# Self and cross scores as plain fp32 products, four heads at once, and another split of the PSUM banks

## The chip, the cores and the metric

The kernel runs on one core of one Trainium2 chip. The metric is device time in microseconds (us), lower is better. Engines are named as in the profile: PE is the matmul engine (PEld its loads of the stationary operand), DVE the vector engine, ACT the scalar engine, POOL the GpSimd engine, SP the queue that issues most DMAs.

## The reference

Four transformer layers on x of 4 x 256 x 256 (batch, tokens, width), all in float32, with a context of 4 x 256 x 128. Layer 0 and layer 3 are gated cross attentions to the context (16 heads of 64) with a GELU feed-forward. Layer 1 has a causal self attention with rotary positions, a cross attention to the context and a gated feed-forward with two expert sets chosen by a mask. Layer 2 is a memory attention with one head. The change touches the two attentions of layer 1:

```python
def sdpa(q, k, v, causal):
    scale = 1.0 / np.sqrt(q.shape[-1])
    scores = jnp.einsum('bhqd,bhkd->bhqk', q * scale, k)
    if causal:
        mask = jnp.tril(jnp.ones((q.shape[-2], k.shape[-2]), dtype=bool))
        scores = jnp.where(mask, scores, jnp.finfo(jnp.float32).min)
    p = jax.nn.softmax(scores.astype(jnp.float32), axis=-1).astype(q.dtype)
    return jnp.einsum('bhqk,bhkd->bhqd', p, v)
# self: 16 heads of 16 over 256 tokens, q and k rotated by position, causal
# cross: 16 heads of 8 over 256 tokens of the context, no mask
```

## The kernel before, in words

**Stages.** A loop runs twice; each pass takes two of the four batch elements, called slots, through all layers. A pass goes: x attention of layer 0 and its feed-forward, self attention, cross attention, gated feed-forward, memory attention, x attention of layer 3 and its feed-forward. So each pass has one self stage and one cross stage of 2 x 16 heads, and two x stages of 2 x 16 heads.

**Order.** `schedule()` writes out one list of steps for PE and one for the other engines; each engine goes through its list in order and waits on semaphores. Inside an attention, step i holds the scores of head i, the softmax of head i-1 (`probs`), the turning of the probabilities of head i-4 (`probsT`), and, once in four heads, the value products of four heads that lie 7 steps back (`values`). The two slots follow one another in one stream of 32 heads.

**Per head.** PE makes the scores of two blocks of 128 queries in one PSUM bank. In x and self, DVE adds the mask, writes the result to one of two buffers `masked` and takes the row minimum (L1161); in cross it takes the maximum only (L1167). ACT makes the exponentials (L994). In x DVE divides by the sum (L1180, L1189); in self and cross the division is done after the value products, by a reciprocal of 128 x 256 and a product (L1206 onwards), every eight heads in self and every sixteen in cross. PE transposes the probabilities (L664: four transposes a head, three in self), ACT or DVE copies them out of PSUM (L902, L1175; DVE takes two of eight heads in self and cross), and PE makes the value products (L701 x, L709 self, L715 cross). In self and cross four heads' value products run in four column strips of the array.

**Scores before.** In x two heads of 64 rows run at once in the two row halves of the array, in plain fp32 (L605, `paired_scores`). In self and cross q and k are split into a part rounded to fp32r and the rest, which are stacked along the contraction: q as (high, high, rest, rest), k as (high, rest, high, rest). So one fp32r product of 4 x 16 = 64 rows (self, L627) or 4 x 8 = 32 rows (cross, L635) gives the whole score, one head at a time. The splits are made by DVE: for self in step `rotary` (L1247 to L1262, each of four token tiles a pass), for cross in `ksplit` (L1269, L1273) and `qsplit` (L1288 to L1293). The stacked tiles are turned by PE in step `stackT` (L751, in units of four transposes) and copied out by ACT as fp32r (L902). For self a token tile has four such units, two of q and two of k; for cross each slot has two of k and two of q. In self a stage begins with projections (L726), rotary and `stackT` of four tiles, tile n-1 being turned behind the projections of tile n.

**Banks.** The eight PSUM banks are dealt out in rings: scores four (0 to 3), transposed probabilities three (4 to 6), values one (7), all other products four (4 to 7). Before it writes a score bank, PE waits until the head that used it last has been read: by DVE's mask in x and self, by ACT's exponentials in cross.

**DMAs.** Weights are loaded by SP ahead of their stages; none of these loads is touched.

Of the kernel before, what the change touches and what calls it, by code (L numbers as in the profile page):

```python
# [36 lines left out]
H = 16  # L37
# [15 lines left out]
RINGS = {"scores": (0, 4), "probsT": (4, 3), "values": (7, 1), "others": (4, 4)}  # L53
# [6 lines left out]
def schedule():  # L60
# [163 lines left out]
def fused_layers(  # L224
# [34 lines left out]
    with ExitStack() as ctx:  # L259
# [53 lines left out]
        for s in range(SLOTS):  # L313
# [12 lines left out]
            qs.append(place(f"qs{s}", [P, 8, T], F32R, at=big))  # L326
            ks.append(place(f"ks{s}", [P, 8, T], F32R, at=big + 8 * KB))
            qc.append(place(f"qc{s}", [P, 4, T], F32R, at=big))
            kc.append(place(f"kc{s}", [P, 4, T], F32R))
# [20 lines left out]
        q_tmp = place("q_tmp", [P, 2, H, 4, SD], at=probsT_at)  # L350
        k_tmp = place("k_tmp", [P, 2, H, 2, 2, SD], at=probsT_at + 8 * KB)
        rot_a = place("rot_a", [P, 2, H, SD], at=probs_at)
        rot_b = place("rot_b", [P, 2, H, SD], at=probs_at + 2 * KB)
        kc_tmp = place("kc_tmp", [P, SLOTS, TT * H, 2, 2, CD], at=probsT_at + 8 * KB)

        qc_tmp = [place(f"qc_tmp{s}", [P, TT * H, 4, CD], at=slot_at[s] + 8 * KB) for s in range(SLOTS)]
        qc_raw = [place(f"qc_raw{s}", [P, TT * H, CD], at=slot_at[s] + 12 * KB) for s in range(SLOTS)]
# [121 lines left out]
        split_no = {step: n + 1 for n, step in enumerate(st for st in vector_order if st[0] in ("ksplit", "qsplit"))}  # L479
# [88 lines left out]
        def _(pe):  # L568
# [24 lines left out]
            def paired_scores(phase, s, hd):  # L593

                for a in range(2):
                    wait_scores_bank(head_no(phase, s, hd + a))
                if hd % 4 == 0:

                    wait_drained(pe, ("qproj", phase, s, hd // 4))  # L600
                    wait_drained(pe, ("kproj", phase, s, hd // 4))
                for t in range(TT):
                    for a in range(2):
                        key, r = ("scores", phase, s, hd + a), slice(XD * a, XD * a + XD)
                        last = mm(bank_of(key)[:, wide(t)], qT[s][r, hd // 2, tok(t)], kT[s][r, hd // 2, :],  # L605
                                  start=True, stop=True, tile_position=(XD * a, 0))
                        if t == TT - 1:
                            last.then_inc(filled[unit[key][0]], 1)

            def scores(phase, s, hd):  # L610
                kind = PHASES[phase]
                if kind == "x":
                    if hd % 2 == 0:
                        paired_scores(phase, s, hd)
                    return
# [3 lines left out]
                if kind == "self":  # L619
                    if hd == 0:  # L620
                        for u in range(8):
                            wait_drained(pe, ("stackT", phase, s, u))
                    head = head_of(phase, hd)
                    j, r = head // 2, slice(64 * (head % 2), 64 * (head % 2) + 64)
                    for t in range(TT):
                        n = (t + 1) * P
                        last = mm(S[:, t, 0:n], qs[s][r, j, t * P:(t + 1) * P], ks[s][r, j, 0:n], start=True, stop=True)  # L627
                elif kind == "cross":
                    if hd == 0:
                        for u in range(2 * TT):  # L630
                            wait_drained(pe, ("stackT", phase, s, u))
                    head = head_of(phase, hd)
                    j, r = head // 4, slice(32 * (head % 4), 32 * (head % 4) + 32)
                    for t in range(TT):
                        last = mm(S[:, t, :], qc[s][r, j, t * P:(t + 1) * P], kc[s][r, j, :], start=True, stop=True,  # L635
                                  tile_position=(32 * (head % 4), 0))
                else:
                    wait_drained(pe, ("hT", 3, s, 0))
                    wait_drained(pe, ("mem", 3, s, 0))
                    for t in range(TT):  # L640
                        for k in range(KD):
                            last = mm(S[:, t, :], hT[s][:, 0, k, t * P:(t + 1) * P], kmem[s][:, k, :],
                                      start=(k == 0), stop=(k == KD - 1))
# [110 lines left out]
            with pe.Fori(0, ITERS) as it:  # L754
                for step in matrix_order:
# [75 lines left out]
                    elif kind == "stackT":  # L831
                        if phase == 1:
                            t, u = i // 4, i % 4
                            if u == 0:
# [3 lines left out]
                            if u < 2:  # L838
                                tiles = [q_tmp[:, buf, 8 * u + 2 * j:8 * u + 2 * j + 2, :, :] for j in range(4)]
                            else:  # L840
                                tiles = [k_tmp[:, buf, 8 * (u - 2) + 2 * j:8 * (u - 2) + 2 * j + 2, :, :, :] for j in range(4)]
# [542 lines left out]
```

## Time and profile before

| what | us |
|---|---|
| three runs: median (lowest, highest) | 1055.39 (1053.78, 1061.71) |
| profiled execution: its span (no other time of it is given) | 1056.3 |
| PE busy in the span | 968.7 |
| PEld busy | 722.4 |
| DVE busy | 523.5 |
| ACT busy | 503.1 |
| POOL busy | 37.3 |

How to read it: busy time is the union of the instructions' durations on an engine. Matmuls overlap in the array, so a busy PE is not an array at its peak, and the time between the starts of two instructions says more than the duration of one.
### The profile page before, as it was taken

How to read it: one execution, taken by the hardware profiler on the slowest of the kernel's cores; microseconds unless marked ns; L12 is line 12 of the kernel's file. 1: busy time of each engine (PE TensorE's matmuls, PEld its weight loads, DVE VectorE, ACT ScalarE, POOL GpSimd, SP SyncE). 2: the span in 40 equal slices, each digit the busy share in tenths (PEclk: the TensorE clock that was granted, in tenths of full speed). 3: DMA queues.
4: the chain of work that ended last, by engine and by line, in shares of the span. 5: the costliest groups of instructions: out<-in, count | busy, mean ns of one | idle time of the engine just before them, and what ended most of it. 6: DMA issues, size and time to landing. Idle time of an engine off the chain costs nothing.

```text
span 1056.3 us, 16567 instructions
## 1 busy us (share of the span) xinstructions
PE 968.7 (92%) x5840; PEld 722.4 (68%) x5840; DVE 523.5 (50%) x1861; ACT 503.1 (48%) x1310; POOL 37.3 (4%) x56
## 2 busy tenths in 40 slices
PE   4998999998989999899979989999889899898998
PEld 3765886566658776667856658766666687676676
DVE  2198246576554214594122963466755431148920
ACT  2597213664651024793335962157467210449921
POOL 3000100000000001000000010000000000010000
PEclk9999999697999999999989999998979999999999
DMA  7210313000000020000322003310000000200022
GB/s 238 99 54 2 113 35 133 1 2 1 1 1 1 1 80 1 1 1 2 120 65 81 2 1 120 113 48 2 2 1 2 2 1 0 80 1 1 2 75 75
DMA packets 25398, 41.14 MB, mean 39 GB/s; under 512 B 2496, under 2 KB 18960, under 8 KB 25312
## 3 DMA queue, kind: packets, MB, share of 16 engines
q1 hardware_dynamic: 22656, 33.25, 9.3%
q0 software_dynamic: 912, 3.51, 1.0%
q10 hardware_dynamic: 1744, 3.28, 0.9%
q8 instruction: 50, 0.82, 0.3%
q14 instruction: 36, 0.29, 0.1%
HBM read 38.98 MB, written 1.05 MB: 38 GB/s over the span
## 4 chain that ended last, share of the span: by engine, by line
PE 63%; DVE 23%; issue 7%; ACT 5%; ACTq 1%; POOL 1%; DMA 0%; SPq 0%; DVEq 0%; POOLq 0%
PE bank L726 33%; PE bank L742 10%; DVE masked L1161 8%; PE bank L664 6%; DVE probs L1189 5%; PE bank L715 3%; PE bank L635 3%; PE bank L751 3%; ACT probs L994 2%; PE bank L701 2%; DVE qT L1199 1%; DVE h L1206 1%; PE bank L709 1%; PE bank L627 1%; DVE rsum L1180 1%
## 5 line engine op out<-in xcount | busy, mean ns | idle before, releaser
L994 ACT ACTIVATE probs<-masked,negmax 128x256 f32<-128x256 f32 (+1 forms) x384 | 176.4, 483 | 28.6 <-DVE negmax L1161 28.5
L664 PE MATMUL bank<-ident,probs 128*128 128x128 f32 x976 | 166.7, 299 | 20.4 <-DVE probs L1189 14.5
L664 PEld LDWEIGHTS bank<-ident,probs 128*128 128x128 f32 x976 | 109.1, 147 | 74.4 <-issue 54.7
L902 ACT ACTIVATE probsT<-bank 128x512 f32<-128x512 f32 (+1 forms) x228 | 127.8, 566 | 49.2 <-PE bank L664 48.8
L1161 DVE CUSTOM_DVE_ANT_0 masked<-bank,media 128x256 f32<-128x256 f32 x256 | 97.2, 419 | 64.2 <-PE bank L605 64.2
L726 PE MATMUL bank<-hT,w_gu 128*128 128x256 f32 (+1 forms) x384 | 84.7, 381 | 3.5 <-DVE hT L1143 3.5
L1189 DVE TENSOR_SCALAR probs<-probs,rsum 128x256 f32<-128x256 f32 x256 | 80.9, 358 | 4.6
L726 PEld LDWEIGHTS bank<-hT,w_gu 128*128 128x128 f32 (+1 forms) x384 | 68.0, 179 | 19.1 <-DVE hT L1143 4.0
L605 PE MATMUL bank<-kT,qT 64*128 64x256 f32 x512 | 71.5, 399 | 5.2 <-DVE negmax L1161 4.2
L701 PE MATMUL bank<-probsT,v 128*64 128x256 f32 x512 | 65.4, 400 | 3.4 <-ACT probsT L902 3.4
L1167 DVE TENSOR_REDUCE negmax<-bank 128x2 f32<-128x512 f32 x68 | 45.8, 688 | 45.6 <-PE bank L635 38.1
L1229 DVE SCALAR_TENSOR_TENSOR x<-bank,gates,x 128x512 f32<-128x512 f32 x16 | 12.0, 751 | 113.0 <-PE bank L742 112.9
L726 PE MATMUL bank<-hT,w_q 128*128 128x256 f32 x256 | 57.2, 382 | 5.2 <-ACT hT L935 5.2
L605 PEld LDWEIGHTS bank<-kT,qT 64*128 64x128 f32 x512 | 47.1, 186 | 19.2 <-DVE negmax L1161 15.8
L935 ACT ACTIVATE hT<-bank,gains 128x256 f32<-128x256 f32 x40 | 19.6, 543 | 85.2 <-PE bank L751 85.2
L994 ACT ACTIVATE probs<-bank,negmax 128x256 f32<-128x256 f32 x136 | 56.1, 495 | 4.9 <-DVE negmax L1167 4.8
L726 PEld LDWEIGHTS bank<-hT,w_q 128*128 128x128 f32 x256 | 48.1, 190 | 14.0 <-ACT hT L935 7.8
L742 PE MATMUL bank<-w_o,qT 128*128 128x256 f32 x256 | 57.0, 381 | 0.0
L726 PE MATMUL bank<-hT,w 128*128 128x256 f32 x256 | 56.9, 379 | 0.0
L742 PE MATMUL bank<-w,g_act 128*128 128x256 f32 x256 | 56.2, 379 | 0.0
L742 PEld LDWEIGHTS bank<-w_o,qT 128*128 128x128 f32 x256 | 48.1, 190 | 7.6 <-issue 1.5
L1161 DVE CUSTOM_DVE_ANT_0 masked<-bank,causal 128x128 f32<-128x128 f32 (+1 forms) x128 | 40.2, 355 | 26.2 <-PE bank L627 16.3
(149 smaller groups left out, 1371.2 us busy)
## 6 DMA issues: line engine op xcount, KB each, us to landing
w<-L_W SPq DMA_DIRECT2D x8, 1024.0 KB, 6.5
w_kv<-L_Wkv SPq DMA_DIRECT2D x8, 512.0 KB, 4.7
w_q<-L_Wq SPq DMA_DIRECT2D x4, 1024.0 KB, 7.5
w_o<-L_Wo SPq DMA_DIRECT2D x4, 1024.0 KB, 9.9
w_gu<-L_v_gate SPq DMA_DIRECT2D x2, 688.0 KB, 4.3
w_gu<-L_l_gate SPq DMA_DIRECT2D x2, 688.0 KB, 5.7
w_gu<-L_v_up SPq DMA_DIRECT2D x2, 688.0 KB, 6.9
w_gu<-L_l_up SPq DMA_DIRECT2D x2, 688.0 KB, 8.1
```

The lines of the kernel that those rows point to most:

```text
L605: last = mm(bank_of(key)[:, wide(t)], qT[s][r, hd // 2, tok(t)], kT[s][r, hd // 2, :], start=True, stop=True, tile_position=(XD * a, 0))
L635: last = mm(S[:, t, :], qc[s][r, j, t * P:(t + 1) * P], kc[s][r, j, :], start=True, stop=True, tile_position=(32 * (head % 4), 0))
L664: last = tr(PT[:, at:at + P], probs[:, n % PROBS, t, k * P:(k + 1) * P], ident[:, :])
L701: last = mm(O[XD * (a % 2):XD * (a % 2) + XD, T * (a // 2):T * (a // 2) + T], v[s][:, k, hd * XD:(hd + 1) * XD], pt[:, k * T:(k + 1) * T], ...
L715: last = mm(O[32 * a:32 * a + 32, at:at + T], columns, pt[:, k * T:(k + 1) * T], start=first and at == 0, stop=final and at == T, tile_pos ...
L726: last = mm(bank_of(key)[0:rows, cols], stationary, moving, start=(n == 0), stop=(n == len(terms) - 1))
L742: last = mm(bank_of(key)[:, wide(t)], tiles[:, k, tok(t)], weights, start=(n == 0), stop=(n == len(terms) - 1))
L902: return nc.scalar.activation(dst, src, ACT.Copy, scale=scale)
L994: last = nc.scalar.activation(probs[:, n % PROBS, t, 0:cols], scores, ACT.Exp, bias=negmax[:, n % SMALL, t:t + 1], scale=sign, **summed)
L1161: last = nc.vector.tensor_tensor_reduce(out=masked[:, n % MASKED, t, 0:cols], in0=bank_of(step)[:, t * T:t * T + cols], in1=mask, scale=1. ...
L1167: nc.vector.tensor_reduce(negmax[:, n % SMALL, :], bank_of(step)[:, :].rearrange("p (t k) -> p t k", t=TT), AX_X, ALU.max, negate=True).th ...
L1189: last = ts(p_t, p_t, rsum[:, n % SMALL, t:t + 1], None, ALU.mult)
```

## The change

Self and cross scores become plain fp32 products of 16 and 8 rows. The operands are no longer split: q and k are laid out so that each head stands in the first 16 or 8 of a group of 32 partitions, and four heads that stand in the four groups are multiplied together, each in its own row quarter of the array and into its own score bank. `scores_together` does this for self and cross, and also the pairs of x; for block t of queries it goes through the heads of the group, and PE waits for a head's bank when it comes to that head in block 0. The value products and the order of the steps stay as they are. The rotary step has one addition in two halves in place of the addition, two casts and two subtractions; `ksplit` and `qsplit` keep one operation a token tile. For self a token tile has two units of `stackT` (one of q, one of k) instead of four. Rings: scores five banks (0 to 4), transposed probabilities two (5, 6), values one (7), others three (5 to 7).

```diff
-RINGS = {"scores": (0, 4), "probsT": (4, 3), "values": (7, 1), "others": (4, 4)}
+RINGS = {"scores": (0, 5), "probsT": (5, 2), "values": (7, 1), "others": (5, 3)}
+
+TOGETHER = {"x": 2, "self": 4, "cross": 4}
...
-            run("stackT", 1, s, 4 * t + 4, 4 * t)
+            run("stackT", 1, s, 2 * t + 2, 2 * t)
...
+            def scores_together(phase, s, hd):
+
+
+                kind = PHASES[phase]
+                if kind == "x":
+                    if hd % 4 == 0:
+                        wait_drained(pe, ("qproj", phase, s, hd // 4))
+                        wait_drained(pe, ("kproj", phase, s, hd // 4))
+                elif hd == 0:
+                    for u in range(2 * TT):
+                        wait_drained(pe, ("stackT", phase, s, u))
                 for t in range(TT):
...
+                    for a in range(TOGETHER[kind]):
+                        if t == 0:
+                            wait_scores_bank(head_no(phase, s, hd + a))
+                        key, n = ("scores", phase, s, hd + a), T
+                        if kind == "x":
+                            q, k, j, r, rows = qT[s], kT[s], hd // 2, XD * a, XD
+                        elif kind == "self":
+                            n = (t + 1) * P
+                            q, k, j, r, rows = qs[s], ks[s], (hd + a) // 4, 32 * ((hd + a) % 4), SD
+                        else:
+                            q, k, j, r, rows = qc[s], kc[s], (hd + a) // 4, 32 * ((hd + a) % 4), CD
+                        last = mm(bank_of(key)[:, t * T:t * T + n], q[r:r + rows, j, tok(t)], k[r:r + rows, j, 0:n],
+                                  start=True, stop=True, tile_position=(r, 0))
                         if t == TT - 1:
                             last.then_inc(filled[unit[key][0]], 1)
...
-                        then(tt(rot_a, rot_a, rot_b, ALU.add))
-
-                        q, k = rot_a[:, 0, :, :], rot_a[:, 1, :, :]
-                        q2 = q.unsqueeze(2).to_broadcast([P, H, 2, SD])
-                        copy(q_tmp[:, buf, :, 0:2, :].bitcast(F32R), q2)
-                        k2 = k.unsqueeze(2).to_broadcast([P, H, 2, SD])
-                        then(copy(k_tmp[:, buf, :, :, 0, :].bitcast(F32R), k2))
-                        tt(q_tmp[:, buf, :, 2:4, :], q2, q_tmp[:, buf, :, 0:2, :], ALU.subtract)
-                        tt(k_tmp[:, buf, :, :, 1, :], k2, k_tmp[:, buf, :, :, 0, :], ALU.subtract).then_inc(stack_ready, 1)
+
+                        for c in range(2):
+                            a, b = (r[:, :, :, :].rearrange("p w (g a c) d -> p (w g) a c d", a=4, c=2)[:, :, :, c, :]
+                                    for r in (rot_a, rot_b))
+                            dst = qk_tmp[:, buf, :, :, :].rearrange("p w (g c a) d -> p (w g) c a d", a=4, c=2)[:, :, c, :, 0:SD]
+                            last = tt(dst, a, b, ALU.add)
+                        last.then_inc(stack_ready, 1)
...
-                        flat = bank_of(cq)[:, 0:TT * DC].rearrange("p (h d) -> p h d", d=CD)
-                        ins = ts(qc_raw[s][:, :, :], flat, float(CD) ** -0.5, None, ALU.mult)
-                        ins.then_inc(drained[unit[cq][0]], 1)
-                        wait_drained(dve, cq)
-                        q2 = qc_raw[s][:, :, :].unsqueeze(2).to_broadcast([P, TT * H, 2, CD])
-                        then(copy(qc_tmp[s][:, :, 0:2, :].bitcast(F32R), q2))
-                        tt(qc_tmp[s][:, :, 2:4, :], q2, qc_tmp[s][:, :, 0:2, :], ALU.subtract).then_inc(split_ready, 1)
+                        heads = bank_of(cq)[:, 0:TT * DC].rearrange("p (t a n d) -> p t n a d", t=TT, n=4, d=CD)
+                        for t in range(TT):
+                            last = ts(qc_tmp[s][:, t, :, :, 0:CD], heads[:, t], float(CD) ** -0.5, None, ALU.mult)
+                        last.then_inc(drained[unit[cq][0]], 1)
```

## Rows read from the trace of the kernel before

**Rows 1.** The page: span, busy time of the engines, chain that ended last by engine.

```profile
span 1056.3 us, 16567 instructions
...
PE 968.7 (92%) x5840; PEld 722.4 (68%) x5840; DVE 523.5 (50%) x1861; ACT 503.1 (48%) x1310; POOL 37.3 (4%) x56
...
PE 63%; DVE 23%; issue 7%; ACT 5%; ACTq 1%; POOL 1%; DMA 0%; SPq 0%; DVEq 0%; POOLq 0%
```

**Rows 2.** Windows: stretch, length, busy PE, PEld, DVE, ACT, POOL, PEclk, DMA, GB/s.

```profile
440.00:489.00 49.00, 45.36 (x350) 30.28 (x346) 43.77 (x206) 44.05 (x146) 0.00 (x0) 1.00 0.01 2
187.00:207.00 20.00, 19.71 (x117) 12.26 (x117) 9.77 (x55) 13.58 (x37) 0.00 (x0) 0.57 0.01 2
207.38:227.53 20.15, 20.15 (x209) 13.42 (x208) 17.40 (x76) 14.96 (x42) 0.00 (x0) 1.00 0.01 2
...
255.00:268.65 13.65, 13.65 (x67) 8.73 (x69) 5.98 (x9) 9.28 (x23) 0.00 (x0) 0.51 0.00 1
273.05:296.96 23.91, 23.91 (x229) 15.82 (x232) 15.23 (x23) 18.21 (x46) 0.00 (x0) 1.00 0.01 2
...
712.50:722.20 9.70, 9.70 (x56) 5.99 (x56) 4.70 (x27) 6.56 (x19) 0.00 (x0) 0.50 0.01 3
```

**Rows 3.** Timeline, self at full clock: start, length, instruction, count, idle before and releaser.

```profile
217.38 1.76 DVE L1206 RECIPROCAL h<-bank 128x256 f32<-128x256 f32 x1
...
218.13 0.49 PE L627 MATMUL bank<-ks,qs 64*128 64x128 f32 x2
...
218.56 0.55 PE L664 MATMUL bank<-ident,probs 128*128 128x128 f32 x3
219.03 0.49 PE L627 MATMUL bank<-ks,qs 64*128 64x128 f32 x2
...
220.98 1.49 ACT L994 ACTIVATE probs<-masked,negmax 128x128 f32<-128x128 f32 x4 [2.19 <-DVE negmax L1161]
```

**Rows 4.** Timeline, scores of successive heads at half clock: two in self, two in cross.

```profile
190.84 0.79 PE L627 MATMUL bank<-ks,qs 64*128 64x128 f32 x2
...
192.40 0.79 PE L627 MATMUL bank<-ks,qs 64*128 64x128 f32 x2
...
257.15 0.79 PE L635 MATMUL bank<-kc,qc 32*128 32x256 f32 x2
...
258.92 0.79 PE L635 MATMUL bank<-kc,qc 32*128 32x256 f32 x2
```

**Rows 5.** Timeline, cross at full clock: scores, transposes, values (32 in four rows).

```profile
275.97 0.49 PE L635 MATMUL bank<-kc,qc 32*128 32x256 f32 x2
...
276.40 0.66 PE L664 MATMUL bank<-ident,probs 128*128 128x128 f32 x4
...
276.98 0.50 PE L635 MATMUL bank<-kc,qc 32*128 32x256 f32 x2
...
279.01 0.66 PE L715 MATMUL bank<-probsT,vc 128*32 128x256 f32 x8
...
280.91 0.50 PE L635 MATMUL bank<-kc,qc 32*128 32x256 f32 x2
```

**Rows 6.** Chain of waits: start, length; sixteen transposes of one tile, dense fp32 products.

```profile
165.88 1.75 PE bank L751 x16
...
508.08 10.36 PE bank L726 x48
```

**Rows 7.** Timeline, the last token tile of self before it is turned.

```profile
182.28 1.09 PE L751 MATMUL bank<-ident,q_tmp 128*128 128x128 f32 x8 [0.83 <-DVE k_tmp L1262]
```

**Rows 8.** Timeline, the first scores of x: two pairs of heads.

```profile
49.26 1.60 PEld L605 LDWEIGHTS bank<-kT,qT 64*128 64x128 f32 x16 [0.33 <-issue]
49.26 2.00 PE L605 MATMUL bank<-kT,qT 64*128 64x256 f32 x16
```

**Rows 9.** Timeline, x: a copy of turned probabilities and the next transposes.

```profile
464.83 0.57 ACT L902 ACTIVATE probsT<-bank 128x512 f32<-128x512 f32 x1
...
465.01 0.66 PE L664 MATMUL bank<-ident,probs 128*128 128x128 f32 x4
```

More of the change, by code:

```diff
@@ L618, in scores @@
                 S = bank_of(key)[:, :].rearrange("p (t k) -> p t k", t=TT)
[L619 to L643, printed above, removed]
+                wait_drained(pe, ("hT", 3, s, 0))
+                wait_drained(pe, ("mem", 3, s, 0))
+                for t in range(TT):
+                    for k in range(KD):
+                        last = mm(S[:, t, :], hT[s][:, 0, k, t * P:(t + 1) * P], kmem[s][:, k, :],
+                                  start=(k == 0), stop=(k == KD - 1))
                 last.then_inc(filled[unit[key][0]], 1)
@@ L832, in _ @@
                         if phase == 1:
-                            t, u = i // 4, i % 4
-                            if u == 0:
+                            t, which = i // 2, i % 2
+                            if which == 0:
                                 pe.wait_ge(stack_ready, nth[("rotary", 1, s, t)])
                             buf = (s * TT + t) % 2
[L838 to L841, printed above, removed]
+                            tiles = [qk_tmp[:, buf, which, 4 * j:4 * j + 4, :] for j in range(4)]
                         else:
                             t, which = i % TT, i // TT
-                            if t == 0:
-                                pe.wait_ge(split_ready, split_no[("ksplit", "qsplit")[which], 2, s, 0])
-                            if which == 0:
-                                tiles = [kc_tmp[:, s, H * t + 4 * j:H * t + 4 * j + 4, :, :, :] for j in range(4)]
-                            else:
-                                tiles = [qc_tmp[s][:, H * t + 4 * j:H * t + 4 * j + 4, :, :] for j in range(4)]
+                            if t == 0 and which:
+                                wait_drained(pe, ("cq", 2, s, 0))
+                            elif t == 0:
+                                pe.wait_ge(split_ready, split_no[("ksplit", 2, s, 0)])
+                            tmp = qc_tmp[s] if which else kc_tmp[:, s]
+                            tiles = [tmp[:, t, j, :, :] for j in range(4)]
                         turn(step, tiles)
@@ L1267, in _ @@
                         for t in range(TT):
-                            k2 = both[:, t, 0, :, :].unsqueeze(2).to_broadcast([P, H, 2, CD])
-                            last = copy(kc_tmp[:, s, H * t:H * t + H, :, 0, :].bitcast(F32R), k2)
-                        then(last)
-                        for t in range(TT):
-                            k2 = both[:, t, 0, :, :].unsqueeze(2).to_broadcast([P, H, 2, CD])
-                            last = tt(kc_tmp[:, s, H * t:H * t + H, :, 1, :], k2,
-                                      kc_tmp[:, s, H * t:H * t + H, :, 0, :], ALU.subtract)
+                            last = copy(kc_tmp[:, s, t, :, :, 0:CD], both[:, t, 0, :, :].rearrange("p (a n) d -> p n a d", n=4))
                         last.then_inc(split_ready, 1)
```

42 lines of the change are left out of this document (15 added, 27 removed).

## The prediction, as put on record before the change was run

> **What bounds the kernel now.** I read the page first, then the stretches by window, then the order of instructions inside them. On the page TensorE (PE) is busy 92% of the span and carries 63% of the chain that ended last, VectorE (DVE) 23% [rows 1]. That is an average; the change touches two of the seven kinds of stage, so the stretches decide. The profiled span is 1056.3 us, 0.9 us above the median of the runs shown, 1055.39; no other time of that execution is given, so I sum against the span and take the difference off the median.
>
> The windows show three regimes [rows 2]. In the layer-0 and layer-3 attentions (x) PE, DVE and ScalarE (ACT) are all near 90%. In self attention from 207.38 to 227.53 PE shows 20.15 of 20.15 us busy at full clock; in cross attention from 273.05 to 296.96 it is 23.91 of 23.91 us, with ACT and DVE well below. In the opening of each self and cross stage the granted clock is 0.50, the 1.2 GHz level, though PE is busy throughout: 9.70 us in the second self stage, most of 187 to 207 in the first, 13.65 us in cross.
>
> The order of instructions says who really waits. Self at full clock: a head's two score products start at 218.13, its transposes at 218.56, the next scores at 219.03, 0.90 us a head [rows 3]. But DVE enters its long reciprocal at 217.38 straight from a mask, without waiting, and ACT then starves 2.19 us until DVE has masked again. Eight heads take 10.07 us (20.15 / 2), of which PE's are 8 x 0.90 plus two value groups of about 1.45. So the ACT-DVE ring takes as long as PE: a shorter PE alone gains nothing there. At half clock PE alone rules: 1.56 us a head in self, 1.77 in cross [rows 4]. Cross at full clock is PE's: 0.43 scores + 0.58 transposes = 1.01 a head, 1.90 a value group, 5.95 for four heads [rows 5].
>
> **The change, part by part.**
>
> *Fewer turned tiles for self.* Each of 4 tiles per pass turns 2 units instead of 4. Sixteen transposes take 1.75 us [rows 6], so eight fewer save 0.87 us a tile, 3.5 a pass. They lie between projections on a PE that is otherwise continuous, so all of it counts. The last tile also waits 0.83 us for DVE's split [rows 7]; the change drops two casts and two subtractions, so that wait goes. Two passes: 2 x (3.5 + 0.8) = -8.6 us. ACT's copies halve with them. What is late next is the rotary chain of the last tile, which the preceding projection covers. The smaller splits of cross sit under half-clock transposes and the feed-forward products: nothing, and if that cover went they would save time, not cost it.
>
> *Four heads' scores at once.* No row has four row quarters at work; I bound a group of four heads (16 instructions of 256 columns in cross, since an fp32 product is two). Dense fp32 work runs at 10.36 / 48 = 0.216 us an instruction [rows 6]; in two row halves the x scores run 16 in 2.00 us, the last lasting about 0.40, so 0.107 apart [rows 8]: two halves do work together. The column-quartered value products run four abreast: 32 in 1.90 us, 0.059 each [rows 5]. From below, four abreast: 16 x 0.054 + 0.2 for filling = 1.07. From above, one after another: 16 x 0.216 = 3.45 + 0.2. If the loads of the stationary operand, which in the x pairs also start 0.107 apart (16 in 1.60 us [rows 8]), can't go faster: 1.7 + 0.2 = 1.9. I take 1.3 in cross and 1.1 in self (half of its products are 128 wide), nearer the four-abreast row than the loads'.
>
> The Trainium skill, "TensorE: Matmul & The Clock Gate", section LDWEIGHTS, speaks against the change: a load costs its columns, 128 / 1.2 = 107 ns, however few rows it has. By that page, as an estimate, a group would take 16 x 0.107 = 1.7 us plus filling; by its table of packed products (four row tiles: 3.07 times as fast) 3.45 / 3.07 = 1.1. No run here yet tells which.
>
> *Cross at full clock.* Four heads: 1.3 scores + 16 transposes at 0.109 = 1.74 + 1.90 values + two changes of array mode at about 0.15 (the 0.58 of four transposes against 4 x 0.109) = 5.25 against 5.95. ACT has about 18.2 / 4 = 4.6 us busy per four heads [rows 2] and must wait a little for each group, so 5.0 is its floor: -0.7 for each of some 5.5 groups a stage, two stages: -8 us.
>
> *Self at full clock.* PE drops to about 1.1 + 12 x 0.109 + 0.3 + 1.45 = 4.2 per four heads against 5.04; the ring keeps 10.07 for eight. Cover: the exponentials and the reciprocal. Nothing gained; if scores cost 1.9, PE needs 4.95, so close that 1 us in all may be lost.
>
> *The openings at half clock* (prices doubled). Self: scores 2.2 / 4 = 0.55 + three transposes 0.65 + 0.05 = 1.25 a head against 1.56; ten heads to the first values, -3, and in the first pass five more, -4.5: -7.5 in all. Cross: 0.65 + 0.88 + 0.07 = 1.6 against 1.77, ten heads, two stages: -3.4.
>
> *Banks.* Scores get five, transposed probabilities two, other products three. In x a transpose at 465.01 would have to wait for the copy that ends at 464.83 + 0.57 [rows 9], 0.5 us with the signal. The fifth score bank lets PE run earlier in exchange, and DVE, equally full there, sets the pace. I take +2 us; the ends are 0 and +16 (32 groups of four heads in the four x stages x 0.5). Three banks for projections: fills of about 1.7 us (eight instructions at 0.216) against copies of 0.57 [rows 6, 9], so nothing; without that margin, one copy a unit.
>
> *The added wait.* PE's fourth score of a group waits for the head two before it; behind it queue the transposes of the last four heads, on which ACT's copies wait. That is the 0.3 or so in ACT's floor of 5.0.
>
> Sum: -8.6 - 8 - 7.5 - 3.4 + 2 = -25.5, about **1030 us**.
>
> **Rivals.**
>
> *A. The clock holds* (25%). The openings ran at 1.2 GHz while PE did fp32r scores and transposes; in x, with fp32 scores and the same transposes, the clock is 1.00 from 440 to 489 [rows 2]. If fp32 scores do that in self and cross too, the openings run at ACT's pace. Self: 1.05 us a head (14.96 / 16 and some waiting) against 1.56, 25 heads, -12.5 in place of -7.5. Cross: 1.2 (18.21 / 16 and some waiting) against 1.77, 20 heads, and the first value groups 1 us shorter, -13 in place of -3.4: 1016. Against it: PE will idle more, with a group only every 4 us.
>
> *B. The loads decide* (17%), the row of 0.107 taken as a floor. Groups cost 1.9, twice that at half clock: self opening 0.95 + 0.65 + 0.05 = 1.65 a head against 1.56, +2; cross opening 1.90 against 1.77, +3; cross at full clock 5.85 against 5.95, -1; self +1; banks +2; tiles -8.6: -2, 1054. The rule of the Trainium skill on loads, cited above, would have this come about.
>
> *C. Two banks throttle x* (10%): the full 0.5 per four heads, +16 in place of +2: 1044. For it: ACT is 90% busy in x (44.05 of 49 us [rows 2]), so its copies come late. Against: DVE is as full as PE there, and the fifth score bank gives slack back.
>
> *D. The quarters don't overlap* (8%), that is, the change doesn't do what it says. A group costs 3.65 in cross and 2.8 in self. Cross: 3.65 + 1.74 + 1.90 + 0.3 = 7.6, +1.6 x 16 groups = +26; self 2.8 + 1.3 + 0.3 + 1.45 = 5.9, +0.8 x 16 = +13; tiles -8.6, banks +2: about 1088. It turns slower where a group passes about 2.0 us. The x pairs speak against it [rows 8].
>
> The forecast itself has 40%, its own range 1020 to 1040.
>
> **How the numbers follow.** About 1% (10.5 us) is what a measurement here can tell from no change. A and the forecast, 65%, and about half of C are faster by more than that: 0.70. B and the rest of C are within: 0.21. D and a stray end are slower: 0.09. The range leaves out D, the upper part of B and the far end of A: 1012 to 1053.
>
> **What would show it.** The turned tiles: 64 transposes fewer of them in all, and no wait of PE before the last unit. The scores: 16 instructions for four heads of cross inside about 1.3 us; 1.9 means B, over 3 means D. Self: block to block still about 10.1 us at full clock, with PE now idle in it. Cross: four heads in 5.0 to 5.3. Clock: openings at 0.50 until values run, or 1.00 for A. x: four heads take as long as before; waits of the transposes for ACT's copies there mean C. The forecast is wrong if x lengthens, if the clock falls in the middle of self where PE idles, or if the group is load-bound.

## The result, and the profile after

The changed kernel takes 1067.49 us (median of four runs, 1066.22 to 1074.87). The kernel before, run beside it, takes 1058.55 (four runs, 1053.78 to 1063.12). The ratio is 1.0104, with a 95% interval of 1.0053 to 1.0156: about 1% slower, where 1030 us, 2.4% faster, had been predicted. The profiled execution after has a span of 1066.2 us, 9.9 us more than that of before [rows 1].

The page of the changed kernel: span, busy time by engine.

```profile
span 1066.2 us, 16831 instructions
...
PE 948.2 (89%) x6032; PEld 703.3 (66%) x6032; DVE 497.5 (47%) x1825; ACT 498.3 (47%) x1294; POOL 37.5 (4%) x56
```

PE is busy 20.5 us less and DVE 26.0 us less than before [rows 1], and still the span grew. So the work did shrink, and waits and a lower clock took its place. Where they are is read from the start of the first score product of each stage, which every kernel of this study has. The stretches between these starts, from the timelines, add up to the span (the line numbers of the code differ from kernel to kernel; "x" is the attention of layer 0 or 3):

| from first scores to first scores, us | before | after |
|---|---|---|
| start to x (layer 0) | 49.3 | 50.0 |
| pass 1: x to self (feed-forward, projections, turned tiles) | 134.9 | 131.9 |
| pass 1: self to cross | 67.7 | 71.8 |
| pass 1: cross to x (gated feed-forward, memory) | 181.3 | 182.4 |
| pass 1: x (layer 3) to x (layer 0) of pass 2 | 138.7 | 140.7 |
| pass 2: x to self | 134.9 | 130.4 |
| pass 2: self to cross | 64.0 | 71.3 |
| pass 2: cross to x | 181.3 | 182.9 |
| pass 2: x to the end | 104.2 | 104.9 |

The fronts of the self stages gained 7.5 us together, and the self attentions lost 11.3. The stretches from cross to x lost 2.7 instead of gaining. (Between the two passes, the stretches that begin with x also differ by up to 1.6 us that come and go with the clock at the end of the x attention; the last section shows it.)

The self attention of the changed kernel, two turns of eight heads, that is from the start of one normalising block of DVE to the start of the next but one, by window (columns as in [rows 2]):

```profile
200.04:225.64 25.60, 19.82 (x241) 12.67 (x241) 17.50 (x77) 16.44 (x45) 0.00 (x0) 0.87 0.01 1
```

Before, the same two turns took 20.15 us with PE busy throughout at clock 1.00 [rows 2]. Now they take 25.60, PE is idle 5.8 us of them, and its clock averages 0.87. The timeline inside shows what PE waits for (start, length, instruction, count, idle time before and its releaser):

```profile
212.85 1.76 DVE L1194 RECIPROCAL h<-bank 128x256 f32<-128x256 f32 x1 [0.66 <-PE bank L701]
213.18 0.94 PE L617 MATMUL bank<-ks,qs 16*128 16x128 f32 x16
...
214.04 0.88 PE L656 MATMUL bank<-ident,probs 128*128 128x128 f32 x6
...
215.10 0.76 DVE L1198 TENSOR_TENSOR hT<-h,expert 128x256 f32<-128x256 f32 x2
...
216.45 1.49 ACT L982 ACTIVATE probs<-masked,negmax 128x128 f32<-128x128 f32 x4 [2.62 <-DVE negmax L1149]
...
216.89 0.55 DVE L1163 COPY probsT<-bank 128x384 f32<-128x384 f32 x1
...
217.50 0.55 PE L656 MATMUL bank<-ident,probs 128*128 128x128 f32 x3 [2.58 <-DVE probsT L1163]
...
219.29 0.71 PE L701 MATMUL bank<-probsT,vs 128*32 128x128 f32 x8
...
221.20 1.22 PE L617 MATMUL bank<-ks,qs 16*128 16x128 f32 x16
...
222.44 0.29 DVE L1149 CUSTOM_DVE_ANT_0 masked<-bank,causal 128x128 f32<-128x128 f32 x1 [2.61 <-PE bank L617]
...
224.90 0.44 PE L701 MATMUL bank<-probsT,vs 128*32 128x128 f32 x8
```

And the clock after the wait, by window:

```profile
217.50:222.00 4.50, 4.50 (x50) 3.06 (x54) 1.86 (x12) 3.21 (x10) 0.00 (x0) 0.62 0.02 4
```

Follow it from the top. DVE enters its block at 212.85 (reciprocal, product, two gates) and leaves it at 215.8. PE makes four heads' scores and turns two heads, which fills both banks for transposed probabilities. The third head needs a bank whose content DVE is to copy out. That copy stands in DVE's queue behind the block and the masks of two heads, at 216.89. So PE stands still for 2.58 us, and behind the blocked transposes wait the value products and the next four heads' scores. PE works on at a lower clock, 0.62 on average from 217.5 to 222 (eight value instructions take 0.71 us together at 219.29, and 0.44 at 224.90), the next scores are made only at 221.20, and now DVE waits 2.61 us for them. Before, PE never stood still here [rows 2, 3].

Now the parts of the change that did what was forecast. First, from the chain of waits, a token tile's transposes (x16 in 1.75 us before [rows 6]); then, from the timeline, the last two tiles, which begin with no wait (0.83 us of waiting before [rows 7]):

```profile
168.10 0.87 PE bank L743 x8
```

```profile
180.01 1.94 PE L743 MATMUL bank<-ident,qk_tmp 128*128 128x128 f32 x16
```

Timeline, one group of four heads' scores in cross, with its loads and the transposes that follow:

```profile
276.84 0.74 PEld L617 LDWEIGHTS bank<-kc,qc 8*128 8x128 f32 x16 [0.17 <-issue]
276.84 1.15 PE L617 MATMUL bank<-kc,qc 8*128 8x256 f32 x16
...
277.92 0.77 PE L656 MATMUL bank<-ident,probs 128*128 128x128 f32 x5
```

Sixteen instructions hold PE for 1.08 us (276.84 to 277.92), and in self for 0.86 (213.18 to 214.04). Four quarters do run abreast.

### The profile page after: what moved, and what is told of

Its sections match the earlier page's. It is cut to its first block, busy times and chain, and to the rows that moved or that the text cites. A ratio compares the mean times of both kernels' runs of the same rounds, so it can differ in the third digit from the quotient of the medians.

```text
span 1066.2 us, 16831 instructions
## 1 busy us (share of the span) xinstructions
PE 948.2 (89%) x6032; PEld 703.3 (66%) x6032; DVE 497.5 (47%) x1825; ACT 498.3 (47%) x1294; POOL 37.5 (4%) x56
## 4 chain that ended last, share of the span: by engine, by line
PE 63%; DVE 22%; issue 7%; ACT 5%; ACTq 1%; POOL 1%; DMA 1%; SPq 0%; POOLq 0%; DVEq 0%
PE bank L718 33%; PE bank L734 10%; DVE masked L1149 8%; PE bank L656 6%; DVE probs L1177 5%; PE bank L617 3%; PE bank L707 3%; PE bank L701 3%; PE bank L743 2%; PE bank L693 2%; DVE h L1194 2%; ACT probsT L890 1%; DVE qT L1187 1%; ACT probs L982 1%; DVE rsum L1168 1%
## 5 line engine op out<-in xcount | busy, mean ns | idle before, releaser
L656 PE MATMUL bank<-ident,probs 128*128 128x128 f32 x976 | 161.5, 299 | 53.2 <-ACT probsT L890 23.3
L1155 DVE TENSOR_REDUCE negmax<-bank 128x2 f32<-128x512 f32 x68 | 43.6, 683 | 42.6 <-PE bank L617 35.3
```

The costliest lines, as they stand in the source:

```text
L656: last = tr(PT[:, at:at + P], probs[:, n % PROBS, t, k * P:(k + 1) * P], ident[:, :])
L1155: nc.vector.tensor_reduce(negmax[:, n % SMALL, :], bank_of(step)[:, :].rearrange("p (t k) -> p t k", t=TT), AX_X, ALU.max, negate=True).th ...
```

## The experiments

Three theories went in. **Theory 1**: two banks for transposed probabilities put PE behind copies that queue behind DVE's block; PE idles, and the clock falls. **Theory 2**: four heads' scores in a bunch starve DVE, whatever the banks. **Theory 3**: the loss lies in the three banks for other products. Ratios are to the kernel before, run beside each.

### The old rings with four heads at once

```diff
-RINGS = {"scores": (0, 5), "probsT": (5, 2), "values": (7, 1), "others": (5, 3)}
+RINGS = {"scores": (0, 4), "probsT": (4, 3), "values": (7, 1), "others": (4, 4)}
```

> The changed kernel with the banks dealt out as before (scores four, transposed probabilities three, others four); scores still four heads at once. Theory 1 (two banks for transposed probabilities put PE's transposes behind DVE copies that queue behind the normalising block of DVE; PE idles and the clock falls): the 2.6 us waits of PE's transposes for DVE's copy in self go below 1, eight heads of self at full clock take 10.1 to 10.8 us in place of 12.8, and the time is 1040 to 1052 us. Theory 2 (four heads at once come too late in a bunch, and DVE starves for scores whatever the banks): self stays at 12 us or more per eight heads and the time at 1064 us or more; with only four score banks it could even grow, to 1075. Theory 3 (the cost lies in the three banks for other products): self stays at 12.8 us, only the gated feed-forward and memory stretch gains 1 us a pass: 1063 to 1066.

Measured: 1072.07 us, ratio 1.0157 [1.0122, 1.0192]. By the time and by self (12.77 and 13.84 us from block to block) this is what theory 2 expected; theories 1 and 3 missed. The stages say more: self to cross 68.8 and 67.3 us (better than the changed kernel by 3.0 and 4.0), but cross to x 189.9 and 190.0 (worse by 7.4 and 7.1). In self PE's wait had not gone. It had moved to the score banks. Timeline, self:

```profile
208.66 1.76 DVE L1194 RECIPROCAL h<-bank 128x256 f32<-128x256 f32 x1
...
212.28 1.64 PE L617 MATMUL bank<-ks,qs 16*128 16x128 f32 x10 [2.80 <-DVE negmax L1149]
```

With four score banks the fourth score of a group needs the mask of the head just before the group, and that mask stands behind the same block. In cross, where a bank is free only after the exponentials, the same dependence stops PE (8 waits, 7.9 us, in the first cross stage) and then DVE:

```profile
272.62 1.12 PE L617 MATMUL bank<-kc,qc 8*128 8x256 f32 x10 [0.72 <-ACT probs L982]
...
273.37 0.69 DVE L1155 TENSOR_REDUCE negmax<-bank 128x2 f32<-128x512 f32 x1 [3.15 <-PE bank L617]
```

Four heads of cross take 6.55 us here (value group to value group, 268.58 to 275.13), more than before the change [rows 5]. So theory 1 was too narrow: it is not the transposed banks alone, but, in self, whichever ring runs out while DVE is in its block. This run alone does not refute theory 2; the next one and the copies-first run do. And four at once needs five score banks in cross, as the run with the rings by stage shows.

### The new rings alone

```diff
-RINGS = {"scores": (0, 4), "probsT": (4, 3), "values": (7, 1), "others": (4, 4)}
+RINGS = {"scores": (0, 5), "probsT": (5, 2), "values": (7, 1), "others": (5, 3)}
```

> The kernel before with the new rings alone (scores five, transposed probabilities two, others three); split scores, one head at a time. Theory 1: self goes from 10.1 to 11 us or more per eight heads, with waits of PE's transposes for DVE's copies, and the time rises by 6 to 20 us to 1064 to 1078. Theory 2: the rings harm only together with the bunched scores; self stays within 0.4 us of 10.1 and the time within 4 us of before. Theory 3: the gated feed-forward and memory stretch is 1 us longer in each pass, self is unchanged: plus 2 to 4 us.

Measured: 1098.82 us, ratio 1.0403 [1.0368, 1.0438]. The direction is theory 1's, the size (some 43 us) twice the upper end of what it expected. Eight heads of self take 13.4 us (206.36 to 219.74), and self to cross takes 81.1 and 83.0 us. Timeline and window, self:

```profile
206.36 1.76 DVE L1206 RECIPROCAL h<-bank 128x256 f32<-128x256 f32 x1 [1.10 <-PE bank L709]
...
210.40 0.55 DVE L1175 COPY probsT<-bank 128x384 f32<-128x384 f32 x1
...
211.01 0.71 PE L664 MATMUL bank<-ident,probs 128*128 128x128 f32 x3 [1.61 <-DVE probsT L1175]
```

```profile
206.36:233.13 26.77, 23.56 (x209) 14.96 (x210) 17.58 (x77) 16.22 (x44) 0.00 (x0) 0.87 0.01 2
```

The same wait stands here without any bunch of scores. Two banks for transposed probabilities are enough for it, and theory 2, as the whole cause, falls.

### A shorter block

The reciprocal is taken over 32 of its 256 columns; the kernel leaves the other 224 out, so most of the output is not divided by its own sum.

```diff
-then(nc.vector.reciprocal(rsums, O[:, T:2 * T]))
+then(nc.vector.reciprocal(rsums[:, 0:32], O[:, T:T + 32]))
```

> The changed kernel with the reciprocal of the normalising block taken over 32 of 256 columns (so the output is not divided as it should be); rings as in the changed kernel. Theory 1: the wait of PE's transposes is the length of DVE's block, so it falls from 2.6 to about 1 us, the fall of the clock in self goes with it, and eight heads take under 10.5 us; the time falls by 12 to 25 us against the changed kernel. Theory 2: the block was not in the way; DVE's waits of 2.6 us for scores remain, eight heads take 12.8 less at most the 1.5 us of the reciprocal itself, and the time falls by under 8 us.

Measured: 1045.35 us, ratio 0.9896 [0.9857, 0.9934], some 22 us below the changed kernel. Timeline and window (two turns of eight heads), self:

```profile
208.58 0.36 DVE L1194 RECIPROCAL h<-bank 128x32 f32<-128x32 f32 x1 [0.66 <-PE bank L701]
...
211.83 0.55 PE L656 MATMUL bank<-ident,probs 128*128 128x128 f32 x3 [1.18 <-DVE probsT L1163]
...
215.21 0.29 DVE L1149 CUSTOM_DVE_ANT_0 masked<-bank,causal 128x128 f32<-128x128 f32 x1 [1.06 <-PE bank L617]
```

```profile
198.75:218.41 19.66, 16.68 (x241) 11.04 (x241) 14.70 (x76) 16.43 (x45) 0.00 (x0) 1.00 0.01 2
```

The block is 1.40 us shorter, PE's wait is 1.40 us shorter (2.58 to 1.18), and eight heads fall by 3.0 us (12.8 to 9.8), twice the 1.4 taken out: I put the rest down to the clock, back at 1.00, and to the scores that come earlier (DVE waits 1.06 us for them in place of 2.61). What is taken off the block comes off PE's wait, one for one. That is theory 1's number and not theory 2's.

### Two heads at once

```diff
-TOGETHER = {"x": 2, "self": 4, "cross": 4}
+TOGETHER = {"x": 2, "self": 2, "cross": 2}
```

> The changed kernel with two heads at once in self and cross instead of four; rings as in the changed kernel (scores five, transposed probabilities two). Theory 1: the wait of the transposes for DVE's copy behind its block remains (2 us or more), self stays at 12 us or more per eight heads, and the time is within 6 us of the changed kernel, since scores cost only some 0.3 us more per four heads. Theory 2: with scores every second head DVE's waits of 2.6 us for scores go below 1, self returns to about 10.5 us and the time falls by 10 us or more.

Measured: 1093.06 us, ratio 1.0369 [1.0323, 1.0416], some 25 us above the changed kernel. Both theories missed the size. The wait stayed, as theory 1 had it (6.0 us in the first self stage, three times), and DVE's waits for scores rose, 13.7 us against 10.8 in the changed kernel, where theory 2 wanted them gone. From the list of waits:

```profile
PE bank L656 <- DVE probsT L1163: 6.0, 3, 2.5
```

What both got wrong is the price of a pair. Timeline, cross:

```profile
273.86 0.73 PEld L617 LDWEIGHTS bank<-kc,qc 8*128 8x128 f32 x8 [0.17 <-issue]
273.86 1.13 PE L617 MATMUL bank<-kc,qc 8*128 8x256 f32 x8
274.92 0.20 PEld L656 LDWEIGHTS bank<-ident,probs 128*128 128x128 f32 x2 [0.33 <-issue]
```

A pair holds PE for 1.06 us, as long as a group of four. Two such pairs cost 2.1 us per four heads where the split products before took 4 x 0.43. So this run can't tell the bunch from its price: it refutes only that a smaller bunch is cheaper.

### The copies first, by ACT

In self and cross a copy of transposed probabilities goes ahead of the exponentials and the mask of its step, and DVE copies heads 1 and 5 of eight, so that the copy which PE needs during the block is ACT's.

```diff
-MOVES, MOVED = 8, (1,4)
+MOVES, MOVED = 8, (1,5)
...
+            early = first_phase in (1, 2) and 0 <= i - LAG_T < len(items)
+            if early:
+                vector.append(("probsT", *items[i - LAG_T]))
...
```

> The changed kernel, rings as there, in which ACT and DVE take the copy of the transposed probabilities of head i-4 before, not after, the exponentials of head i-1 and the mask of head i (self and cross only), and DVE copies heads 1 and 5 of eight instead of 1 and 4: so the copy that PE waits for is made by ACT while DVE normalises, not behind it. All work is kept. Theory 1 (the copy stands in the queue behind DVE's block): the wait of 2.6 us goes, eight heads of self take 10.5 us or less, from the first scores of self to the first scores of cross takes 63 to 67 us in place of 71.5, and the time is 1048 to 1060 us. Theory 2 (the bunched scores starve DVE whatever the copies do): that stretch stays above 70 us and the time at 1063 or more.

Measured: 1078.47 us, ratio 1.0195 [1.0142, 1.0248]. By the total, theory 1 missed; by the stage that it speaks of, it holds. Timeline and window, self:

```profile
210.35 1.76 DVE L1199 RECIPROCAL h<-bank 128x256 f32<-128x256 f32 x1
...
212.19 0.49 ACT L895 ACTIVATE probsT<-bank 128x384 f32<-128x384 f32 x1 [0.17 <-PE bank L661]
...
212.73 0.55 PE L661 MATMUL bank<-ident,probs 128*128 128x128 f32 x3 [0.31 <-ACT probsT L895]
```

```profile
200.25:220.45 20.20, 18.19 (x241) 11.93 (x241) 17.59 (x78) 16.44 (x45) 0.00 (x0) 1.00 0.01 2
```

ACT copies at 212.19, while DVE is in its block; PE's wait is 0.31 in place of 2.58; the clock is 1.00; eight heads take 10.10 us again with all of the work in place and four heads' scores still in a bunch. That ends theory 2. Self to cross takes 65.5 and 65.7 us, 6.3 and 5.6 less than after. The loss is in cross: 196.0 and 194.9 us to x against 182.4 and 182.9. There ACT now stands at a copy while the exponentials that would free score banks wait behind it (the run of both edits below shows it).

### Other heads for DVE, order kept

```diff
-MOVES, MOVED = 8, (1,4)
+MOVES, MOVED = 8, (1,5)
```

> The changed kernel in which DVE copies heads 1 and 5 of eight instead of 1 and 4, the order of the queues as in the changed kernel: ACT's copy then stands behind an exponential that itself waits for DVE's mask behind the block. Theory 1: the wait only changes its name, from DVE's copy to ACT's, and keeps about 2.5 us; the time is within 5 us of the changed kernel, 1061 to 1071. If it were only that DVE is the engine that copies, not the place in the queue, the wait would go and the time would fall to 1060 or less.

Measured: 1069.98 us, ratio 1.0119 [1.0081, 1.0156], no different from the changed kernel, as theory 1 expected. The list of waits in the first self stage (what waited, for what, total, times, longest) has PE wait for ACT where it waited for DVE:

```profile
PE bank L656 <- ACT probsT L890: 10.0, 7, 3.2
```

The same list of the run before, with the copy moved ahead:

```profile
PE bank L661 <- ACT probsT L895: 2.7, 8, 0.5
```

ACT's copy stands behind an exponential, which waits for a mask behind DVE's block. So the engine that copies does not matter; the place in the queue does. The Trainium skill, "TensorE: Matmul & The Clock Gate", section "Architectural detail: the array is 16× 32×32, not 1× 128×128", says that ACT and DVE take their instructions strictly in order; this pair of runs agrees, 10.0 us of waits against 2.7 in the run before with the copy moved ahead.

### Rings by stage

The new rings (five, two, one) in cross alone; the old ones (four, three, one, four) everywhere else.

```diff
-RINGS = {"scores": (0, 5), "probsT": (5, 2), "values": (7, 1), "others": (5, 3)}
+RINGS = {"scores": (0, 4), "probsT": (4, 3), "values": (7, 1), "others": (4, 4)}
+CROSS = {"scores": (0, 5), "probsT": (5, 2), "values": (7, 1)}
...
-        first, banks = RINGS[ring]
+        first, banks = CROSS[ring] if phase == 2 and ring in CROSS else RINGS[ring]
...
```

> The changed kernel with the old rings (four, three, one, four) in all stages but cross, and the new ones (five, two, one) in cross. Expected from the stages of the two kernels that have either: x and the fronts as with the old rings, self as with the old rings (67 to 69 us from first scores to first scores of cross), cross as in the changed kernel (182.5 us to the next x scores in place of 189.9): 1050 us, 1045 to 1055. Rival: the stages depend on each other through the clock or through the late DVE, so that cross does not come back: 1060 or more.

Measured: 1047.58 us, ratio 0.9923 [0.9891, 0.9954]: inside the range expected, and the change as a whole turns from a loss to a gain by the banks alone. Cross to x is 179.3 us in both passes. Self to cross is 71.6 and 67.3, where 67 to 69 was expected, still above before: PE waits there for the masks, 7.5 us in the first pass:

```profile
PE bank L626 <- DVE negmax L1158: 7.5, 4, 2.8
```

### Both

New rings in self and cross, copies first in both, old rings elsewhere: the two edits above together, with `NARROW[ring] if phase in (1, 2)` in place of `CROSS[ring] if phase == 2`.

> New rings (five, two, one) in self and cross with the copies first and by ACT as in the run before, old rings (four, three, one, four) everywhere else: 1041 to 1052 us, faster than both kernels, if theory 1 holds: the copies-first gain in self of some 6 us a pass, and about 1 us back in each of the four x stages. If x does not get its 1 us back, or the first self scores wait for bank 4 to be emptied, no better than the copies-first kernel alone.

Measured: 1067.09 us, ratio 1.0092 [1.0061, 1.0123]. The 1041 to 1052 us expected did not come. Self gained as expected (64.5 us to cross in both passes), x too (45.1 us from first to last scores in layer 0 against 46.3), but cross takes 193.0 us to x in both passes. Timeline, cross:

```profile
263.36 1.13 PE L631 MATMUL bank<-kc,qc 8*128 8x256 f32 x10 [0.84 <-ACT probs L996]
...
265.16 0.60 ACT L904 ACTIVATE probsT<-bank 128x512 f32<-128x512 f32 x1 [1.86 <-PE bank L670]
```

PE waits 0.84 us for exponentials to free a bank, and ACT, with the copy first in its queue, waits 1.86 us for the transposes that PE makes only after those scores. The order that helps self harms cross, since a bank of cross is freed by ACT, and one of self by DVE. This is what broke the expectation of the copies-first run too.

### Copies first in self alone

The edit against the run of both edits: in cross the order, and the heads that DVE copies, are again those of the changed kernel.

```diff
-MOVES, MOVED = 8, (1,5)
+MOVES, MOVED = 8, {1: (1, 5), 2: (1, 4)}
...
-            early = first_phase in (1, 2) and 0 <= i - LAG_T < len(items)
+            early = first_phase == 1 and 0 <= i - LAG_T < len(items)
...
```

> As the run of both edits, but the copies go first (and heads 1 and 5 are DVE's) in self alone; cross keeps the order of the changed kernel, since there copies first took the ten us back that the rings gave. From first scores to first scores the stages are then those of three runs: self to cross 64.5 us as with the copies first, cross to x 179.3 as with the rings by stage: 1040 us, 1035 to 1046, faster than both kernels and than the rings by stage. If the stages do not add (the clock, or the exit of self), 1046 to 1055.

Measured: 1044.22 us, ratio 0.9880 [0.9840, 0.9919], the lowest median of all and faster than both kernels (its interval overlaps that of the rings by stage). Page, and two turns of eight heads of self by window:

```profile
span 1045.0 us, 16831 instructions
...
PE 948.8 (91%) x6032; PEld 707.0 (68%) x6032; DVE 496.9 (48%) x1825; ACT 497.3 (48%) x1294; POOL 37.5 (4%) x56
```

```profile
199.50:219.70 20.20, 17.95 (x235) 11.71 (x227) 17.60 (x77) 16.45 (x46) 0.00 (x0) 1.00 0.01 2
```

Busy times are those of the changed kernel to within 4 us on every engine; 21 us of its span were waiting and clock. It is 4 us above the 1040 expected. Part of that is cross to x at 180.9 in place of 179.3; most lies from x of layer 3 onwards (141.5 and 105.6 us, against 138.5 and 104.0 with the rings by stage), where nothing differs between the two kernels but the clock that was granted. The end of the x attention of layer 3, from its last scores to its last value product, takes 13.45 us there at a mean clock of 0.87, against 11.82 at 1.00 with the rings by stage, in both passes; in the first pass the stretch behind it, up to the next x scores, adds 1.4 us (83.7 at 0.94 against 82.4 at 0.96).

### Four banks for other products

The attentions keep the new rings, the other products get banks 4 to 7 again.

```diff
-RINGS = {"scores": (0, 5), "probsT": (5, 2), "values": (7, 1), "others": (5, 3)}
+RINGS = {"scores": (0, 4), "probsT": (4, 3), "values": (7, 1), "others": (4, 4)}
+ATTENTION = {"scores": (0, 5), "probsT": (5, 2), "values": (7, 1)}
...
```

> The changed kernel with four banks (4 to 7) for other products instead of three; the attentions keep five banks for scores and two for transposed probabilities. It prices the third bank alone. Expected: the stretch from first cross scores to the next x scores (gated feed-forward and memory stage) comes back from 182.6 to about 180 us, x stays as slow as in the changed kernel (46.3 us from first to last scores in the first x stage, 45.1 with the old rings), self stays at 71 us: 1060 to 1064. If three banks for other products cost nothing, 1065 to 1068.

Measured: 1060.17 us, ratio 1.0036 [1.0010, 1.0063]. Cross to x comes back to 180.6 and 181.0 us from 182.4 and 182.9, so the third bank costs 1.9 us a pass in the gated feed-forward and memory stages; x stays slow (46.3 us) and self stays at 72.8 and 71.3. The profiled span is 7.7 us below that of the changed kernel; what goes beyond these 3.8 us lies mostly before the first x scores (47.9 us against 50.0) and in the clock at the ends of x. Theory 3 is a real cause, but a small one.

## Why the prediction was wrong, point by point

**The turned tiles: right.** Predicted -8.6. From the last value product of the layer-0 x attention to the first scores of self it is 76.19 us before and 71.93 after, the same in both passes: -8.5. A tile takes 0.87 us, and the wait before the last is gone.

**The group of four: right, at its lower bound.** 1.08 and 0.86 us against 1.3 and 1.1 taken. This ends rivals B and D. The trace has sixteen loads in 0.74 us, of 0.18 us each. The Trainium skill, "TensorE: Matmul & The Clock Gate", section LDWEIGHTS, has a load cost its columns, which the prediction added up to 1.7 us for sixteen; the measurement decides: loads that go to four row quarters in turn overlap, and adding them up does not hold.

**Cross: mis-sized.** Predicted -8 at full clock and -3.4 in the openings. The first scores to the last value group took 52.69 and 52.68 us before, 51.96 and 52.38 after: -1.0 for both stages. Four heads fell from 5.95 to 5.55 to 5.65, half of what I took. PE, DVE and ACT now wait for one another in turn: from the first to the last value group PE was idle 0.84 us of 38.61 before, and is idle 3.96 of 37.60 now (windows, before and after):

```profile
265.99:304.60 38.61, 37.77 (x367) 24.62 (x367) 19.86 (x29) 26.84 (x64) 0.00 (x0) 0.97 0.00 1
...
268.05:305.65 37.60, 33.64 (x405) 22.08 (x405) 18.95 (x30) 27.72 (x66) 0.00 (x0) 0.98 0.01 2
```

One interval in each stage, where DVE normalises sixteen heads, rose from 5.96 to 6.70. The opening gained nothing (first scores to first values 14.08 us before, 14.36 after). With the rings by stage cross gave -1.95 in each pass.

**Self, "Nothing gained" and the openings: the step that failed, with the banks.** I put the openings at -7.5 and the rest at nothing, because "the ring keeps 10.07 for eight". It went to 12.8. The paragraph on banks prices two banks for transposed probabilities in x alone, and puts them at nothing in self without a reason. I had listed DVE's block, its 2.19 us of starving ACT [rows 3] and the cut to two banks, each in a sentence of its own, and never asked what PE would find in its queue during that block with two banks. The experiments name it: the new rings alone give 13.4 us, a block 1.40 us shorter takes 1.40 us off PE's wait, and the copy moved ahead of the block restores 10.10. The openings gave nothing either (11.33 and 11.62 us to the first values before, 11.51 and 12.53 after): PE waits 1.6 us for masks in each, which it did not before. Even with the wait removed, self to cross is 64.5 us in both passes against 67.7 and 64.0, so -2.7, not -7.5.

**Banks in x: right in kind, the term half of what came.** Predicted +2. From first to last scores x went from 45.32 to 46.28 and from 44.40 to 44.85 in each pass, +2.8 in all; with the old rings it is 45.1 and 44.3. The ends behind the last scores are 0.3 to 0.4 us longer at the same clock, +1.4 in all. PE's transposes wait for ACT's copies in x, as I had it (3.0 us in the first x stage, none before). Rival C's +16 did not come.

**Three banks for other products: wrong, small.** I costed them at nothing; they cost +1.9 a pass, +3.8.

**The clock.** The warning that it might fall "in the middle of self where PE idles" came true (0.87 over two turns, 1.00 before), and it goes with the wait: in the two runs that shorten or remove the wait it is 1.00. Rival A did not come: in the opening of the first self stage the clock still fell:

```profile
187.00:192.00 5.00, 4.69 (x31) 3.19 (x30) 3.39 (x20) 4.46 (x13) 0.00 (x0) 0.57 0.01 2
```

The sum against 9.9 us: tiles -8.5, x +2.8 between its scores and +1.4 in its ends, self +11.3, cross -1.0, other products +3.8, the time before the first x scores +0.7, and -0.6 behind the x attentions of layer 3: 9.9. Of the 35.4 us between this and the -25.5 forecast, self has 18.8, cross 10.4, other products 3.8 and x 2.2. The time before the first x scores varies from 47.8 to 50.1 us among the kernels here; its cause stays open. The stretch from x of layer 3 to the next x varies from 138.1 to 142.2 us; beside the banks in x, that is the clock, as the last section shows.

## What to carry to other kernels

When banks move from one ring to another, walk through the longest uninterruptible block of each engine that empties a bank, and count how many banks PE can fill before that engine comes back: a PE in strict order then waits for most of the block (2.58 us of 2.9 here, 1.18 of 1.5 with the shorter one), and everything behind waits with it. The same ring lengths need not suit two stages: here self was cured by putting the copies ahead of the work that waits for the block, cross was spoilt by that same order, and dealing the banks by stage together with the right order in each was worth 2% on the same work (ratio 0.988 against 1.010).

## What the runs showed of the hardware that was not expected

Fp32 products of 8 rows and 256 columns take the same 1.06 to 1.08 us whether two or four row quarters work: eight instructions or sixteen. So one quarter, not the array, sets the pace: four instructions a quarter, about 0.27 us each with the start and end of the group, against 0.216 for a dense product on the whole array [rows 6]. Loads follow it: eight in 0.73 us, sixteen in 0.74.

A wait of one length need not cost the same clock twice, not even in one kernel. At the end of the layer-0 x attention of the changed kernel PE waits 1.2 us for ACT's copy, in the first pass and in the second:

```profile
102.50 1.12 PE L656 MATMUL bank<-ident,probs 128*128 128x128 f32 x4 [1.20 <-ACT probsT L890]
...
629.36 0.66 PE L656 MATMUL bank<-ident,probs 128*128 128x128 f32 x4 [1.21 <-ACT probsT L890]
```

After the first wait four transposes last 1.12 us, after the second 0.66. The ends of the two x attentions, by window, differ by 1.5 us:

```profile
96.28:109.95 13.67, 10.82 (x73) 6.70 (x73) 6.66 (x28) 7.56 (x23) 0.00 (x0) 0.88 0.01 1
...
623.12:635.26 12.14, 9.29 (x74) 5.94 (x73) 6.67 (x28) 7.58 (x23) 0.00 (x0) 1.00 0.01 1
```

In all kernels here these ends take either 11.7 to 12.2 us at a clock of 1.00, or 13.4 to 13.7 at 0.87 to 0.88. The stretch from the end of layer 3's x attention in the first pass to the next x scores does likewise in the kernels with the new scores: 81.8 to 82.5 us at a mean of 0.96, or 83.4 to 83.7 at 0.94. These two make up most of what differs between the kernels in these stretches.

In cross, PE waited 1.46 us for DVE's copy in two kernels with the same instructions around the wait, rings by stage and copies first in self alone:

```profile
286.84 0.66 PE L665 MATMUL bank<-ident,probs 128*128 128x128 f32 x4 [1.46 <-DVE probsT L1172]
```

```profile
279.81 1.12 PE L670 MATMUL bank<-ident,probs 128*128 128x128 f32 x4 [1.46 <-DVE probsT L1177]
```

After the first, four transposes last 0.66 us; after the second, 1.12. Windows around the two, with PE busy 3.54 us in each, grant 1.00 and 0.78:

```profile
284.00:289.00 5.00, 3.54 (x50) 2.36 (x44) 4.54 (x8) 3.37 (x9) 0.00 (x0) 1.00 0.00 0
```

```profile
277.00:282.00 5.00, 3.54 (x32) 2.23 (x28) 4.51 (x8) 3.41 (x9) 0.00 (x0) 0.78 0.00 0
```

What decides between the two was not tried.
